# Storing gathered rows one block further ahead of the shifted loads in a recommendation tower

### What does this kernel compute?

```python
# ids: (1024, 39); 39 tables of width 16; e: (1024, 39, 16)
e = jnp.stack([tbl_0[ids[:, 0]], ..., tbl_38[ids[:, 38]]], axis=1)
x0 = xk = e
for W in (f0, f1, f2):                       # (39*39, 128), (128*39, 128), (128*39, 128)
    z = jnp.einsum('bfd,bgd->bfgd', x0, xk).reshape(b, f * g, d)
    xk = jnp.einsum('bpd,pm->bmd', z, W)     # kept for the sum
    outs.append(xk)
z = jnp.sum(jnp.concatenate(outs, axis=1), axis=-1)          # (1024, 384)
h = jnp.concatenate([z, dense_ctx], axis=1)                  # (1024, 400)
h = jnp.maximum(h @ W_top1 + b_top1, 0.0)
h = jnp.maximum(h @ W_top2 + b_top2, 0.0)
y = h @ W_top3
```

### Which lines change?

The stores of block 1 move ahead of the load of block 0, and inside the loop the stores of block b+2, instead of block b+1, follow the load of block b. The stores of the last pass are dropped from the loop because there is no block left for them. In block 0 the load of the fourth piece of the second layer's weights now stands ahead of the stores and not behind them. Nothing else is changed: the same transfers, the same waits in each of them, and the same order of GpSimd's gathers.

```diff
@@ -354,6 +354,7 @@
             sp.dma_start(ids[:], a["ids"]).then_inc(s_ids, 16)
             store_x(0)
             sp.dma_start(w0_swapped[0:KR], a["w0_swapped"]).then_inc(s_w0_in, 16)
+            store_x(1)
             for b in range(NB):
                 load_x(b)
                 if b == 1:
@@ -362,10 +363,10 @@
                 if b >= LATE_FROM:
                     for dst, src in LATE[LATE_AT_ONCE * (b - LATE_FROM):LATE_AT_ONCE * (b - LATE_FROM + 1)]:
                         sp.dma_start(dst, src).then_inc(s_late, 16)
-                if b + 1 < NB:
-                    store_x(b + 1)
                 if b == 0:
                     load_w1(sp, 3)
+                if b + 2 < NB:
+                    store_x(b + 2)
             sp.wait_ge(s_y, 1)
             sp.dma_start(out, y[:]).then_inc(s_out, 16)
             sp.wait_ge(s_out, 16)
```

### What did one profiled run look like?

How to read it: one execution, slowest core, us unless ns; L and a number is a source line. 1 busy time by engine, 2 the same in 40 slices (tenths; PEclk the granted TensorE clock), 3 DMA queues, 4 the chain that set the end, 5 groups by cost and what they waited for, 6 DMA issues and landing times.

```text
span 210.9 us, 3198 instructions; the slowest of 8 cores (204.2 to 210.9 us)
## 1 busy us (share of the span) xinstructions
PE 179.2 (85%) x881; PEld 141.4 (67%) x881; DVE 154.4 (73%) x385; ACT 131.7 (62%) x446; POOL 150.6 (71%) x128
## 2 busy tenths in 40 slices
PE   0180988599579999996999699869999999999996
PEld 0030866486448878873887388649778878867994
DVE  0054448496499999999999999996898898980002
ACT  0160459247684897898689768863897898860002
POOL 0778679996884799999999999899698298350000
PEclk9998599889999999999999999976999999995799
DMA  5696783947939304921472163311200000000000
GB/s 120 186 176 135 161 160 87 274 68 159 241 30 225 67 8 85 245 48 10 130 169 23 8 153 51 92 22 42 58 3 2 0 0 5 2 0 0 3 0 0
DMA packets 35112, 17.11 MB, mean 81 GB/s; under 512 B 22761, under 2 KB 33302, under 8 KB 35094
## 3 DMA queue, kind: packets, MB, share of 16 engines
q1 hardware_dynamic: 32895, 14.52, 31.4%
q10 hardware_dynamic: 855, 2.07, 3.5%
q0 software_dynamic: 1344, 0.32, 2.8%
HBM read 15.62 MB, written 1.28 MB: 80 GB/s over the span
## 4 chain that ended last, share of the span: by engine, by line
PE 51%; DVE 18%; DMA 15%; SPq 10%; issue 4%; DVEq 0%; POOL 0%
PE u_ps L779 11%; PE u_ps L780 10%; PE u_ps L783 10%; DVE z L586 8%; DVE acc_v L624 7%; DMA x_block<-emb 6%; SPq L334 6%; PE g_ps_low L808 5%; DMA x_rot<-x_block 5%; PE m_ps L758 2%; DMA emb<-in_tables,at_row 2%; DMA ids<-in_ids 2%; PE m_ps L760 2%; PE m_ps L759 2%; PE u_ps L813 2%
## 5 line engine op out<-in xcount | busy, mean ns | idle before, releaser
L453 ACT ACTIVATE prod<-u_ps,x_cols 128x128 f32<-128x128 f32 x300 | 85.5, 385 | 24.2 <-PE u_ps L783 21.2
L624 DVE SCALAR_TENSOR_TENSOR acc_v<-u_ps,x_cols,acc_v 128x128 f32<-128x128 f32 x284 | 78.5, 339 | 7.5 <-issue 7.1
L400 POOL TENSOR_TENSOR acc_p<-acc_p,prod 128x512 f32<-128x512 f32 (+1 forms) x50 | 66.4, 1329 | 15.8 <-ACT prod L453 11.1
L779 PE MATMUL u_ps<-w_hi,m_hi 128*128 128x512 f32 (+1 forms) x160 | 67.8, 424 | 6.7 <-DVE acc_v L624 6.7
L780 PE MATMUL u_ps<-w_lo,m_hi 128*128 128x512 f32 (+1 forms) x160 | 64.0, 400 | 0.0
L783 PE MATMUL u_ps<-w_hi,m_lo 128*128 128x512 f32 (+1 forms) x160 | 63.9, 399 | 0.0
L377 POOL DMA_INDIRECT emb<-in_tables,at_row x42 | 49.3, 1174 | 8.7 <-issue 5.0
L586 DVE TENSOR_TENSOR z<-x_rot 120x768 f32<-120x768 f32 (+3 forms) x30 | 36.7, 1249 | 12.8 <-DMA x_rot<-x_block 12.4
L779 PEld LDWEIGHTS u_ps<-w_hi,m_hi 128*128 128x128 f32 x160 | 31.0, 194 | 17.1 <-DVE acc_v L624 10.9
L783 PEld LDWEIGHTS u_ps<-w_hi,m_lo 128*128 128x128 f32 x160 | 31.0, 194 | 6.7
L780 PEld LDWEIGHTS u_ps<-w_lo,m_hi 128*128 128x128 f32 x160 | 31.1, 194 | 4.7
(11 more groups left out here) (66 smaller groups left out, 187.4 us busy)
## 6 DMA issues: line engine op xcount, KB each, us to landing
x_rot<-x_block SPq DMA_DIRECT2D x6, 480.0 KB, 8.5
x_rot<-x_block SPq DMA_DIRECT2D x6, 360.0 KB
w<-in_w SPq DMA_DIRECT2D x4, 512.0 KB
g<-in_w ACTq DMA_DIRECT2D x3, 512.0 KB
x_rot<-x_block SPq DMA_DIRECT2D x4, 240.0 KB, 3.7
x_block<-emb SPq DMA_DIRECT2D x24, 32.0 KB, 7.4
wt<-in_wt SPq DMA_DIRECT2D x1, 768.0 KB
x_rot<-x_block SPq DMA_DIRECT2D x4, 180.0 KB
```

Of the source, the lines that this page charges most:

```text
L400: nc.gpsimd.tensor_tensor(acc_p[:, slot, 0:n], before, prod[:, POOLED.index(u) % PR, 0:n], ALU.add)\
L453: return nc.scalar.activation(dst, src, ACT.Copy, **kw)
L624: nc.vector.scalar_tensor_tensor(acc, u_ps[:, i % UR, M * f:M * (f + 1)], x_cols[:, c, FU * g + f:FU * g + f + 1], acc, ALU.mult, ALU.add)\
L779: nc.tensor.matmul(bank, m_hi, w_hi, start=True, stop=False)
```

### How fast was the old version?

| what | value |
|---|---|
| time, median of 3 runs | 210.37 us (209.68 to 212.44) |
| profiled execution, slowest core (core 2) | span 210.9 us |
| spans of the eight cores | 204.2 to 210.9 us |
| TensorE busy | 179.2 us (85%) |
| VectorE busy | 154.4 us (73%) |
| GpSimd busy | 150.6 us (71%) |
| ScalarE busy | 131.7 us (62%) |
| mean DMA rate | 81 GB/s |

### What was expected?

Bound by a relay of GpSimd's gathers and SyncE's ordered queue of gather waits, stores and loads. Losses of 36 us (three blocks), about 4 (the block after) and about 22 (first blocks), together 62, gave 272 us, range 248 to 290.

### What happened to the run time?

New time over old: 1.221, so slower.

The changed kernel takes 258.02 us (median; 256.36 to 259.44). The kernel before, run beside it, takes 211.41 us (209.68 to 213.18). The ratio is 1.221, with a 95% interval of 1.210 to 1.232: slower by 46.6 us. The profiled execution spans 256.7 us on its slowest core, core 6; the one of before spanned 210.9 us on core 2.

The account below looks back on a forecast made before the run.

Parts of the forecast that it names:

- the loads had no slack to take a further gather wait: SyncE's load of block 3, sent by 47.52, landed 9.69 us later at 57.2 and VectorE started on it at once.
- the wait feeds back through GpSimd's program order: GpSimd's gathers follow its additions, which wait for units TensorE holds back until the late load; three blocks lose about 12 us each.
- The period of about 31 us per block: Block 2's start to block 5's last store, 21.5 us, plus 9.7 for the load; three blocks lose 36 us together.
- The first blocks: Blocks before the three slowed ones: about 22 us lost, 13 for block 3's load, an estimated 9 from two earlier loads.
- The block after the last of them: The block following the three slowed ones, whose gathers come earlier in GpSimd's list: about 4 us lost.
- The other side: Next block's gathers already landed when SyncE reaches each store: only about 5 us of store landings saved, 205 us; faster 0.02.

### Why was the prediction right in direction and range, and 14 us too high?

The main cause of the 46.6 us is that every load of shifted copies from block 3 to block 6 was put behind the last gather of the next block in SyncE's ordered queue, and that GpSimd issues that gather only late in the additions at whose end the load is needed. The load of block 4, due when block 3 begins, waits for the last gather of block 5, which GpSimd issues as the fourth of five between its additions of block 2. TensorE then stands still until the gather, its store and the load have come, and the next late gather waits for GpSimd's additions of the block that was held up. With the changed order kept and GpSimd's gathers issued one block earlier, the kernel took 212.24 us in place of 258.02, 1.005 of the kernel before (0.999 to 1.010). With the old order kept and the gathers issued one block later, it took 256.08 us. So it is the distance between a gather and the load that must wait for it, whichever end is moved. The order of the transfers as such, with their collisions, is worth about 3 us: that is what remains between the two orders when both have the earlier gathers (211.77 and 208.43 us).

**That the loads had no slack to take a further gather wait** was right. The load of block 4 moved from 61.39 to 96.24 us, and TensorE's turn waited 8.6 to 11.9 us for its copies in each of five blocks, 49.5 us together.

**That the wait feeds back through GpSimd's program order** was right, and it is most of the loss. Moving only the stores of blocks 4 to 9 ahead cost 38.5 us, 249.0 against 210.6 us. Moving only those of blocks 1 to 3 cost 6.1 us, 216.7 us. The two make 44.6 of the 46.6 us.

**The period of about 31 us per block** was 1.6 us too long: it was 29.6 us ((162.10 - 73.43) / 3, by TensorE's turns of blocks 3 and 6). The prediction added two legs. The first, from the issue of the third transfer of a load to its landing, was put at 9.7 us, from one row of the trace of before; for blocks 4, 5 and 6 it took 6.6, 7.6 and 7.3 us (block 4's was issued at 97.48 us and had landed at 104.03). The second, from the landing of one block's load to the last store ahead of the next block's load, was put at 21.5 us and took 20.6, 21.7 and 20.2 us. Left out were the 1.3 to 1.7 us from a last store to the issue of the third transfer. The means make 7.2 + 20.8 + 1.5 = 29.5 us. The landings are read from VectorE's second product of a block, which waits for the third transfer (start us, us, instruction, in brackets the idle time before it and its releaser; block 3 before, block 4 after):

```profile
57.23 0.96 DVE L586 TENSOR_TENSOR z<-x_rot 120x768 f32<-120x768 f32 x1 [1.01 <-DMA x_rot<-x_block]
```

```profile
104.03 0.96 DVE L587 TENSOR_TENSOR z<-x_rot 120x768 f32<-120x768 f32 x1 [1.53 <-DMA x_rot<-x_block]
```

The prediction took this moment for the start of the block, but TensorE's turn and VectorE's first product need only the first two transfers and stood about 2 us earlier (the turns at 54.88 and 101.57 us). Against the 19.1 us of before, between turns, the period makes 10.4 us lost in each of three blocks, 31.3 us, where the prediction had 36.

**The first blocks were put at 22 us**, 9 of them passed on from the two loads before that of block 3 and 13 for that load itself. They lost 18.6 us (the turn of block 3 at 73.43 in place of 54.88 us): 9.8 until the turn of block 2, as estimated, and 8.8 more until that of block 3. The loads of blocks 0 to 2 each went behind one block's gathers more, as described. The prediction did not name a second way from a late load back to the gathers, through the weights. The turn of block 0 came 4.4 us later (25.21 in place of 20.82 us). Behind it in ScalarE's program order stands its work on the second layer's weights, for which GpSimd's subtractions wait; behind these GpSimd issues the last gather of block 3, for which the load of block 2 now waits. The wait of these subtractions in the view of waits, before and then after (us in total, times, longest):

```profile
POOL w_lo L422 <- ACT w_hi L453: 1.3, 1, 1.3
...
POOL w_lo L423 <- ACT w_hi L454: 6.8, 2, 6.0
```

The issue of that gather in GpSimd's timeline, before and then after (start us, us, instruction):

```profile
33.40 0.94 POOL L377 DMA_INDIRECT emb<-in_tables,at_row  x1 [0.15 <-issue]
...
37.55 0.94 POOL L378 DMA_INDIRECT emb<-in_tables,at_row  x1
```

The load of block 2 went out 7.9 us later (40.54 in place of 32.68 us), and this gather alone came 4.2 us later. No run isolates that share.

**The block after the last of them was put at 4 us** and lost 0.3 us. Its load went out at 176.12 us, just behind the last of a block of three gathers, and the turn waited 0.69 us.

**A term was missing:** 4.4 us came back at the end. From the turn of block 7 to the end the changed kernel took 74.1 us (256.7 - 182.61) and the kernel before 78.5 us (210.9 - 132.45). The trace fits a backlog of GpSimd that the long waits had cleared: its last gather followed this turn by 3.7 us (186.27 - 182.61), before by 8.3 us (140.72 - 132.45). No run isolates this. The sum is 18.6 + 31.3 + 0.3 - 4.4 = 45.8 us, the difference of the two spans.

**The other side, 205 us if the next block's gathers had already landed when SyncE reaches each store,** was not tested as stated. The changed order with the gathers one block earlier comes near it: SyncE still waited 78.9 us for gathers there, but from block 4 to block 7 no turn waited for its load. The waits for stores to land, 17.0 us in the trace of before, did vanish from SyncE's queue, and still nothing was saved: it took 212.24 us, against 208.6 us (ratio to before 0.990, interval 0.986 to 0.994) for the old order with the same earlier gathers. The first loads still went behind more gathers: in these two traces the turn of block 0 stands at 24.52 and 20.60 us, that of block 2 at 42.43 and 39.37 us.

Part of each stall may be paid a second time, on TensorE's clock. The view of busy time by stretches of the changed kernel, from a turn to the end of the next wait (stretch, its length, busy us and instruction counts of TensorE, its weight loads, VectorE, ScalarE and GpSimd, the granted clock, the share of DMA, GB/s):

```profile
73.40:78.40 5.00, 4.97 (x13) 3.93 (x14) 3.59 (x9) 2.64 (x7) 0.34 (x1) 0.50 0.59 165
78.40:92.00 13.60, 13.60 (x73) 11.37 (x72) 13.08 (x38) 10.65 (x39) 10.11 (x8) 1.00 0.07 7
92.00:101.50 9.50, 0.93 (x5) 0.41 (x3) 1.55 (x2) 2.61 (x11) 6.66 (x8) 0.68 0.41 98
```

After a wait of 10.3 us the granted clock is 0.50, 1.2 of 2.4 GHz, for the first 5 us of the block, and a matmul of 512 columns takes 0.43 us instead of 0.23. The Trainium skill, page "TensorE: Matmul & The Clock Gate", section "HAM oscillation — how this bites in real kernels", says that a wait for a DMA between stretches of matmuls can leave each stretch to start at the slow clock; the trace agrees: in each of the five blocks that stalled the first matmuls took 0.43 us. An estimate from these rows: some ten matmuls at 0.2 us more each are about 2 us of the 10.4 us lost per block. It was not isolated by a run.

### What carries over to other kernels?

In a queue that is served in order, moving a transfer ahead also moves its wait ahead, and everything behind it then waits for the same event: before issuing stores earlier, look up when what they store is produced, and by whom. Where the producer is itself driven by the consumer of the queue, a small shift becomes a period per block (here 19.1 to 29.6 us), not a single delay. The distance can be set at either end: here moving the producer of the rows by one block undid all but about 3 us of the loss.

### What did the runs show that was not expected?

A load of shifted copies lets its consumers start before it has landed as a whole: in the changed kernel the turns of blocks 4 to 6 began 5.3 to 7.1 us after the issue of the load, and VectorE's second product, which needs the third transfer, 1.9 to 2.5 us after the turn. To price a wait, take the transfers that its consumer waits for.

Issuing four more gathers ahead, 19 instead of 15, made the kernel before 1.0% faster (ratio 0.986 to 0.994), although GpSimd's first addition began 1.5 us later (35.88 in place of 34.37 us).
